# A new static order of steps for an audio tower on eight cores, with its matmuls of zeros placed anew

### What does this kernel compute?

```python
def tok(x):                                    # x: (4, 750, 192)
    xe = einsum('bld,ed->ble', x, W_in)        # 384 channels
    h  = silu(depthwise_conv(xe, 4 taps) + conv_b)
    y  = einsum('blf,df->bld', silu(h @ W_x.T) * silu(h @ W_z.T), W_out)
    return gamma * (y - mean(y)) / (std(y) + 1e-6) + beta

def attn(x):                                   # 12 heads of 16, causal softmax
    q, k, v = split(x @ w_attn.T + b_attn)
    return softmax(causal(q @ k.T / 4)) @ v @ w_proj.T + b_proj

def ffn(x):                                    # 3 heads of 64 as experts; gate picks 2 of 3 per token
    q, k, v = x @ Wqk + bqk, x @ Wv + bv       # expert 0: conv of q; expert 1: global keys, causally masked
    ys = [softmax(causal(q_e @ k_e.T / 8)) @ v_e for e in range(3)]
    return (stack(ys) * top2_gate(x)) @ Wp + bp

h = tok(x)
h = h + attn(layernorm(h))
h = h + ffn(layernorm(h))
```

### What was edited?

The string is another one, and `WARMERS` has other steps and counts. The steps themselves, their operations and their tiles are the same.

```diff
 ORDER = merged(r"""
-    &cm#acbabama$ACbcbcbacA%CdeA2defnfC2B2ABCB2g4nD2g3FE2gj2k2GFG3liG2lG2KJKMJpo2pLoLo2p2oIqrp2oqr2iq2Iq!rM!
-    O2qOH!3O!psO2s!ONOs2!O2!3OtPOPtq!P!2h!NPt2!2P!2P2!2RP!2RPR!(RP!PQ2!RQ!PRQR!QRQRQ!R!Q2!OSQS!2S!2Q2!S!S2!
-    S4!4Pu!T2!3u!T4u!2T3!2Tu!10UyzvU2yUxzxYXYX+-2ZQw+-Z-+,W.-W,/,:;./:.<-)/;<w):;=)?)=)?<>@)>@)2=[?>]@^_V{3*
+    &bc#bacb2ab$ca%acCaBcBACB2AdAdfCABfmCe2CAg6FngEhFDgj2DklEklGiG7H(J2K2o4Iopoqipq2p2Lr2qrpIqr!2p!q!m!4LO3s
+    O2!sPsnP!sMOoO!tO!2tO!2Ot!t!3OP2O!3P!2Q!PQP!RPRPRPR2P!PQRQ2RQ!QRQ!R!QR!2SQS!S!Qu!Q!S2!S!uMpS3!S!3qT!3u!2
+    T2!TNT3!T!vT!TNu!10xU2yU2zyXx-2V-XY*ZzZ+,+,w+Y,W-.O/P./:<wQ-;:;.)-</):W=<)=;)2>)>)@?@=)[>@?]@^_{3
 """)
-WARMERS = {('xz', 0, 0): 18, ('y', 0): 9, ('qk', 0, 0): 4, ('nt', 1): 23, ('qk', 1, 1): 4,
-           ('s1', 1, 0, 2, 0): 5, ('mt', 0, 0): 1, ('s2', 0, 0, 0, 0): 4, ('pv', 0, 0, 0): 1, ('yt', 0, 1): 2,
-           ('yt', 2, 1): 2, ('ot', 1): 3, ('p', 1): 2, ('n2', 1): 3, ('sf', 1, 0): 7,
-           ('sf', 2, 0): 5}
+WARMERS = {('xe', 1, 0): 15, ('xz', 0, 0): 14, ('y', 0): 13, ('qk', 0, 0): 4, ('nt', 1): 31,
+           ('qk', 0, 1): 4, ('s1', 0, 0, 0, 0): 7, ('v', 1): 2, ('s1', 2, 0, 2, 0): 2, ('s1', 1, 0, 2, 0): 2,
+           ('s2', 0, 0, 0, 0): 2, ('s1', 2, 0, 2, 2): 2, ('yt', 0, 0): 2, ('s1', 0, 1, 3, 0): 5, ('s2', 1, 0, 0, 0): 5,
+           ('ot', 0): 2, ('yt', 2, 1): 2, ('ot', 1): 3, ('p', 1): 4, ('n2', 1): 3,
+           ('sf', 1, 0): 5, ('o2', 0): 2}
```

More of the change, by code:

```diff
@@ L160 @@
 ORDER = merged(r"""
-    &cm#acbabama$ACbcbcbacA%CdeA2defnfC2B2ABCB2g4nD2g3FE2gj2k2GFG3liG2lG2KJKMJpo2pLoLo2p2oIqrp2oqr2iq2Iq!rM!
-    O2qOH!3O!psO2s!ONOs2!O2!3OtPOPtq!P!2h!NPt2!2P!2P2!2RP!2RPR!(RP!PQ2!RQ!PRQR!QRQRQ!R!Q2!OSQS!2S!2Q2!S!S2!
-    S4!4Pu!T2!3u!T4u!2T3!2Tu!10UyzvU2yUxzxYXYX+-2ZQw+-Z-+,W.-W,/,:;./:.<-)/;<w):;=)?)=)?<>@)>@)2=[?>]@^_V{3*
+    &bc#bacb2ab$ca%acCaBcBACB2AdAdfCABfmCe2CAg6FngEhFDgj2DklEklGiG7H(J2K2o4Iopoqipq2p2Lr2qrpIqr!2p!q!m!4LO3s
+    O2!sPsnP!sMOoO!tO!2tO!2Ot!t!3OP2O!3P!2Q!PQP!RPRPRPR2P!PQRQ2RQ!QRQ!R!QR!2SQS!S!Qu!Q!S2!S!uMpS3!S!3qT!3u!2
+    T2!TNT3!T!vT!TNu!10xU2yU2zyXx-2V-XY*ZzZ+,+,w+Y,W-.O/P./:<wQ-;:;.)-</):W=<)=;)2>)>)?@?=)[>@?]@^_{3
 """)
```

### Where does the old version spend its time?

How to read it: one execution, slowest core, us unless ns; L and a number is a source line. 1 busy time by engine, 2 the same in 40 slices (tenths; PEclk the granted TensorE clock), 3 DMA queues, 4 the chain that set the end, 5 groups by cost and what they waited for, 6 DMA issues and landing times.

```text
span 199.1 us, 3206 instructions; the slowest of 8 cores (191.6 to 199.2 us)
## 1 busy us (share of the span) xinstructions
PE 176.3 (89%) x1117; PEld 114.6 (58%) x1117; DVE 115.1 (58%) x249; ACT 94.4 (47%) x166; POOL 60.1 (30%) x92
## 2 busy tenths in 40 slices
PE   7599899999999389873998999999998999999981
PEld 2254896996864174641443557434344658669980
DVE  4159646575593256654689888663111545999811
ACT  2065925333431402151053573667983399975430
POOL 6035575533012301336015430211423100359000
PEclk9879999999999957999589999999999999999999
DMA  4997200000476939367441000000000000000001
GB/s 106 211 261 184 92 0 0 0 2 0 105 73 147 163 64 206 33 147 88 89 86 35 4 0 0 6 0 2 3 0 0 5 0 2 0 0 3 0 0 58
DMA packets 12196, 10.84 MB, mean 54 GB/s; under 512 B 1050, under 2 KB 11673, under 8 KB 12182
## 3 DMA queue, kind: packets, MB, share of 16 engines
q1 hardware_dynamic: 11700, 10.25, 25.3%
q10 hardware_dynamic: 482, 0.41, 1.0%
HBM read 7.70 MB, written 2.92 MB: 53 GB/s over the span
## 4 chain that ended last, share of the span: by engine, by line
PE 56%; DMA 16%; DVE 10%; ACT 9%; SPq 3%; issue 3%; ACTq 0%; DVEq 0%
PE ps L606 9%; DMA ks<-stack11d 8%; PE ps L680 7%; PE ps L537 7%; PE ps L546 6%; PE ps L641 6%; PE ps L661 5%; PE ps L743 4%; DMA xT<-xt_dram 4%; DMA stack11d<-parts 4%; DVE m L1077 3%; ACT pt L862 2%; PE ps L732 2%; DVE cv L1001 2%; PE ps L643 2%
## 5 line engine op out<-in xcount | busy, mean ns | idle before, releaser
L862 ACT ACTIVATE pt<-ps 125x750 f32<-125x750 f32 (+2 forms) x42 | 31.9, 796 | 20.0 <-PE ps L661 19.0
L641 PE MATMUL ps<-ks,qs 96*128 96x375 bf16 (+2 forms) x108 | 24.5, 322 | 8.2 <-DMA ks<-stack11d 7.1
L1314 POOL TENSOR_SCALAR_AFFINE_SELECT pt<-pt 125x500 f32<-125x500 f32 x18 | 11.2, 636 | 45.6 <-ACT pt L862 45.6
L1079 DVE TENSOR_REDUCE m<-ps 125x2 f32<-125x750 f32 (+3 forms) x18 | 18.0, 1022 | 12.1 <-PE ps L643 12.0
L1077 DVE TENSOR_REDUCE m<-ps 125x1 f32<-125x625 f32 (+1 forms) x24 | 20.3, 870 | 5.2 <-PE ps L643 4.9
L661 PE MATMUL ps<-qs,ks 98*128 98x375 bf16 (+2 forms) x108 | 19.1, 293 | 2.0 <-issue 0.8
L641 PEld LDWEIGHTS ps<-ks,qs 96*128 96x128 bf16 x108 | 10.4, 110 | 17.1 <-issue 10.3
L606 PE MATMUL ps<-hs,ws 128*128 128x376 f32 x108 | 19.0, 335 | 0.6 <-ACT hs L816 0.6
L606 PEld LDWEIGHTS ps<-hs,ws 128*128 128x128 f32 x108 | 18.5, 188 | 1.1 <-issue 1.1
L680 PE MATMUL ps<-pt,vaug 125*32 125x375 f32 (+2 forms) x216 | 18.4, 432 | 0.0
L537 PE MATMUL ps<-nT,W 96*128 96x375 f32 x48 | 17.7, 510 | 0.7 <-ACT nT L832 0.4
(11 more groups left out here) (163 smaller groups left out, 299.7 us busy)
## 6 DMA issues: line engine op xcount, KB each, us to landing
W<-w_dram SPq DMA_DIRECT2D x3, 384.0 KB, 9.2
qs<-stack00d SPq DMA_DIRECT2D x2, 562.5 KB, 6.3
W<-w_dram SPq DMA_DIRECT2D x1, 744.0 KB, 16.9
R<-rows_dram SPq DMA_DIRECT2D x1, 626.5 KB
stack00d<-parts SPq DMA_DIRECT2D x2, 281.2 KB, 5.1
stack11d<-parts SPq DMA_DIRECT2D x2, 281.2 KB, 7.4
ks<-stack11d SPq DMA_DIRECT2D x2, 281.2 KB, 7.4
qs<-stack20d SPq DMA_DIRECT2D x2, 281.2 KB, 3.9
```

The costliest lines, as they stand in the source:

```text
L641: nc.tensor.matmul(d[0:WL, c + HALF * v:c + HALF * v + n], q, ks[0:STACK, HG * g + h + k, HTP * v:HTP * v + n], start=True, stop=(v < u))
L862: ins = nc.scalar.activation(heads_pt[:, n % PSLOTS, h:h + heads, a:HALF], ring(key)[0:P, :].rearrange("p (h c) -> p h c", h=heads)[:, :, ...
L1079: ins = nc.vector.tensor_reduce(dst, ring(key)[0:P, :].rearrange("p (h c) -> p h c", h=heads)[:, :, 0:z0], AX.X, ALU.max)
L1314: ins = nc.gpsimd.affine_select(out=diag, in_=diag, compare_op=ALU.is_ge, fill=0.0, base=0, pattern=[[0, HG], [1, P]], channel_multiplier=-1)
```

### How long did it take before?

| | before |
|---|---|
| median of 3 runs, us (lowest to highest) | 202.39 (201.39 to 202.53) |
| profiled execution, us | 200.93 |
| its span on the slowest core (core 4), us | 199.2 |
| spans of the eight cores, us | 191.6 to 199.2 |
| mean granted TensorE clock on core 4 | 0.956 |
| busy, us: TensorE / VectorE / ScalarE / GpSimd | 176.3 / 115.1 / 94.4 / 60.1 |
| 50 to 60 us: TensorE busy, granted clock, DMA share | 10.00, 1.00, 0.77 |
| 60 to 70 us: the same | 5.33, 0.95, 0.88 |
| 70 to 80 us | 8.90, 0.87, 0.75 |
| 80 to 90 us | 7.36, 0.83, 0.50 |
| 90 to 100 us | 7.75, 0.65, 0.39 |
| 100 to 110 us | 9.21, 0.84, 0.24 |
| 110 to 120 us | 9.79, 1.00, 0.01 |

### What was predicted before the run?

TensorE was taken as busy for most of the span, with the attention's DRAM trips setting the pace from 50 to 110 us. Gains of 3 and 2 us less 1 for zeros, net 4, gave 198.4 us, range 194.5 to 203.0.

### Faster or slower?

The kernel now needs 1.6% more time.

| | before | after |
|---|---|---|
| median, us (lowest to highest, 4 runs each) | 202.14 (201.39 to 202.53) | 204.92 (204.70 to 205.81) |
| ratio, 95% interval | | 1.0156 (1.0104 to 1.0208) |
| profiled execution, its slowest span, us | 200.93, 199.2 | 204.70, 203.0 |
| spans of the eight cores, us | 191.6 to 199.2 | 192.5 to 203.0 |
| mean granted clock, slowest core | 0.956 | 0.971 |

The kernel became 1.6% slower, with the matmuls' clock higher than before. Executions in which the cores of a die ran at a lower clock are left out of all ratios; one run had no others and was repeated.

A forecast was written before the change was run, and what follows sets the result against it.

The forecast's parts named there:

- 38 more zeros cost 1 us: Added matmuls of zeros at 0.22 us each, 8.5 us, mostly in idle time; 1 us delay counted, above all before first projection.
- The second write overlaps the first: SyncE's queue, first half: second write issued ahead of the first read, so its 4.6 us wait mostly overlaps the first write.
- The maxima of heads 0 to 3 come first: Attention on TensorE and VectorE: their trip, at 79.15 us before, leaves some 4 us sooner, the second half's keys with it.
- The two later waits: TensorE idle ahead of first shifted scores (2.64 us) and second half's scores (2.21): up to 4.9 us back, 3 counted.
- the clock 2: A steadier granted clock in the stretch from 70 to 110 us gives perhaps 2 us.
- The way to the other side: Writes share DMA engines, first read starts 3 us late, zeros delay ready work: 205 us; chance of slower 0.17.
- the sum: Whole kernel: 3 us from two later waits and perhaps 2 from the clock, against 1 of delay by zeros; net 4 us.

### Why was the prediction wrong?

The prediction was 198.4 us, 194.5 to 203.0; measured were 204.92, outside the range and on the other side.

**The main cause is the 15 matmuls of zeros placed ahead of the first projection.** Taken out of the new kernel, its time fell from 1.0156 to 1.0007 times that of the kernel before; put into the kernel before, alone, they cost 3.7 us (1.0182, interval 1.0122 to 1.0242). Before the change, 13 zeros ended near 6 us and the projection began as its input landed, at 5.9 to 8.2 us over the cores (on three of them just behind the zeros). With 28 zeros it begins at 8.8 to 10.2 us, on every core behind zeros and on none behind data. Convolution, gating, projections and the first write through DRAM hang on that start. The added zeros bought no clock there: on core 4 the clock granted at 0 to 20 us was 1.00, the upper of its two levels, with 13 zeros and with 28, and in the old order 20 matmuls of the projection took 6.49 us behind 28 zeros, and 6.49 to 6.59 us behind 13 on five cores. The Trainium skill, TensorE: Matmul & The Clock Gate, section "Why this matters for your kernels", advises to warm the engine with matmuls first when one wants to benchmark a matmul. By these rows 13 zeros did as much for the projection as 28.

Step by step:

- *38 more zeros cost 1 us, most of them fall in idle time.* This step failed. It named the right place, but the 1 us was a third or less of what the 15 alone cost (3.0 us taken out of the new kernel, 3.7 put into the old one). Idle ahead of that projection was 1.73 us on the slowest core of before, at most 2.03 on the others and none on three; 15 zeros last 3.2 us. The trace showed the difference, but it was not worked out. Nor did the delay at the head cost only its own length: in the old order the first gated matmul moved by 2.4 us on average, and the stage behind it, from the issue of the first write's keys to the first scores, grew by another 1.7. Why that stage grew stays open. The other zeros were not tried one by one.
- *The second write overlaps the first, so the queue gains.* Failed as a gain. The queue's wait for the second write fell from 4.6 to 1.8 us, but the transfers lengthened: on the slowest core the keys' part of the first write went from 9.60 to 11.50 us and the read of the keys from 6.43 to 9.33, at a DMA share of 1.19 and 1.14 at 60 to 70 and 70 to 80 us (0.77 and 0.88 in the ten-us stretches of before that hold the same transfers, 50 to 60 and 60 to 70 us). The Trainium skill, DMA: Bandwidth & Descriptors, section "Rules for kernel authors", says that transfers run on the same 16 DMA engines and interleave, whichever engine issues them. The traces agree: with this queue alone the old kernel took 21.9 us on average from the issue of the first write's keys to the first scores, not 15.9, and lost 3.9 us in all. In the new order, putting the old queue back shortened that stage from 20.2 to 17.4 us, but gained nothing in the end (1.0214 against 1.0156), as the wait reappeared at later scores.
- *The maxima of heads 0 to 3 come first, so their trip leaves some 4 us sooner.* Failed by the time of the kernel: it left 9.0 us later, as the first scores were 10.9 late on the slowest core. Counted from the first scores it left 8.0 us behind them instead of 9.8, so 1.9 sooner, and the second half's keys were read 10.7 us behind them instead of 15.3.
- *The two later waits give back 3 us, and the clock 2.* Both happened on the slowest core, and more: waits of 2.64 and 2.21 us are gone, and the granted clock averaged 0.915 and not 0.80 from 70 to 110 us. By an estimate from these stretches, in which each clock is weighted with TensorE's busy time, that is worth some 3.8 us. These are much of the 7.1 us that the new order won back behind the first scores, and why the clock of the whole run rose while the kernel got slower.
- *The way to the other side* was said to be two writes that share the DMA engines, a late first read, and zeros that delay ready work, for 205 us. The time came out to 0.1 us, but no sum led to it, so that closeness is luck. Of its parts, the zeros are shown to be the loss. The two writes did lengthen each other's stage, without a cost in the new order, and the read of the first keys went out 11.5 us behind its write instead of 9.6, so 1.9 later and not 3.

With the zeros out, the rest of the change is neither gain nor loss (1.0007, 0.9969 to 1.0044). So the 5 us that the sum counted as gains are not there either: it put the new order's opening at nothing, without a reason. Without the zeros the first gated matmul comes at 21.1 us on average (19.0 before), the first write's keys go out at 55.6 us (51.5), and the first scores come at 74.0 us (67.4); what the later stretches win back makes up for these 6.6 us and no more. TensorE's wait for `hs`, the convolution's output ahead of the first gated matmul, is longer in the new order (2.7 to 3.7 us without the zeros, 0.4 to 1.3 before); on six of the eight cores the clock fell behind it, and the first 54 gated matmuls took 10.8 to 11.0 us, where they took 9.5 on all cores before. The chain there runs through the convolution on GpSimd, whose projection came first in the old order and second in the new, and through a VectorE step beside GpSimd's subtraction (below). This part was read from one trace of each kernel; no run put the old opening into the new kernel.

### What carries over to other kernels?

Filler work for the clock is free only up to the moment the awaited data lands, and that moment differs from core to core: subtract the idle time of each core from the filler's length, and charge the rest to everything behind, above all at the head of the kernel. A transfer that is issued earlier on a shared queue is judged by what runs beside it and by who waits next: the same reorder cost 3.9 us in one order of work and nothing that could be measured in another. When a change wins idle time late and loses time early, compare the start times of a few milestones in both traces before adding up waits.

### What did the runs show of the hardware that was not expected?

**A VectorE step took three times as long beside a GpSimd operation.** The step `h`, the product that ends the silu behind the convolution (both inputs in SBUF, 128x375, f32), in the kernel before and after, core 4, and GpSimd's subtraction after:

```profile
15.60 2.32 DVE L1008 SCALAR_TENSOR_TENSOR cv<-th,cv 128x375 f32<-128x375 f32 x2
18.10 0.55 DVE L1008 SCALAR_TENSOR_TENSOR cv<-th,cv 128x375 f32<-128x375 f32 x1 [0.18 <-ACT th L806]
```

```profile
15.32 1.10 DVE L1009 SCALAR_TENSOR_TENSOR cv<-th,cv 128x375 f32<-128x375 f32 x1 [1.15 <-ACT th L807]
...
19.18 3.66 DVE L1009 SCALAR_TENSOR_TENSOR cv<-th,cv 128x375 f32<-128x375 f32 x2 [0.50 <-ACT th L807]
```

```profile
18.15 4.28 POOL L1267 TENSOR_TENSOR ws<-W,ws 128x768 fp32r<-128x768 f32 x2
```

Alone the step takes 0.55 us; beside the subtraction of 18.15 to 22.43 us, two take 1.83 us each, and they stand on the chain. The one at 15.32 us, beside a smaller GpSimd operation, took 1.10 us. A VectorE subtraction of the same size that began together with GpSimd's, at 18.14 us, took only 0.54 us. No run took GpSimd's work away, so the cause is read from the overlap. The Trainium skill, GPSIMD Engine Reference, section "Specifications", says that GpSimd shares its SBUF interfaces with VectorE and contends with VectorE instructions that have two SBUF inputs; the trace agrees, with a factor of 3.3 here.

**In the kernel after, the cores that came first had the shorter stage of transfers.** Two cores of the kernel after and their spans:

```profile
core 3: 192.5 us, clock 0.999
core 4: 203.0 us, clock 0.971
```

In that execution the two cores that issued the first write's keys by 55.2 us (3 and 6) had their first scores 16.9 and 17.5 us later; the six that issued them between 56.9 and 58.1 us took 19.6 to 22.4 us. The same two cores are those whose clock did not fall behind the wait for the convolution's output: their first 54 gated matmuls took 9.46 us, those of the six others 10.78 to 11.04 us. In the kernel before the link is weaker: the longest stage, 18.2 us, was that of a core that issued at 51.4 us, and the last core, at 53.8 us, took 16.6. With the zeros added to the kernel before, the issue times of the eight cores drew together (53.2 to 54.3 us, 50.0 to 53.8 before) and the stage grew from 15.9 to 17.6 us on average. That cores which move in step disturb one another's transfers would explain both; no run separated it from other causes.
